# A layer norm in nine pieces on VectorE, a shorter first guess of its root, and a buffer of its own for the unsplit messages

### What is the reference?

```python
# layer 0, per label d of 4: mean over the neighbours, then a gated unit
agg = einsum('dbmn,bnh->bmdh', mask / (count + 1e-8), hid)
out = relu(agg @ Wd.T + bd)
r, z = sigmoid(out @ Wri.T + hid @ Wrh.T + ..), sigmoid(out @ Wzi.T + hid @ Wzh.T + ..)
n = tanh(out @ Wni.T + bni + r * (hid @ Wnh.T + bnh))
x = layer_norm((1 - z) * n + z * hid)
# layers 1a, 1b, 2, 3: masked attention, a projection, the residual, a norm
x = layer_norm(x + softmax(mask(q @ k.T)) @ v @ W)
layer_norm(x) = (x - mean) / sqrt(var + 1e-5) * gamma + beta
```

### Which lines change?

Four things are edited. The norm's small steps become numbered pieces, 0 to 9, grouped into nine steps of VectorE's order (`LN`), followed by a step that computes the shift and scales the rows; the placing program may put other steps between any two. The first guess of the root is one instruction, `-0.5 * v + 0x5F3759DF` on the bits, in place of a shift and a second instruction. The unsplit messages get memory of their own. The wait for the output store moves from the product that writes them to the step that scales the rows of norm 0 (and to the rare branch for labels above 1). The order of all engines, and the fillers, are placed anew by the same program.

```diff
+LN = [[0, 1], [2], [3], [4], [5], [6], [7], [8], [9]]
+LN_US = (0.27, 0.08, 0.08, 0.08, 0.08, 0.16, 0.08, 0.16, 0.08, 0.08)
...
-    def norm(layer):
+    def norm(layer, *needs):
+        for n, piece in enumerate(LN):
+            us = sum(LN_US[i] for i in piece) + 0.12 * (len(piece) - 1) + (1.33 if layer == "0" and n == 0 else 0.0)
+            add("DVE", ("ln", layer, b, n), us, ("DVE", ("ln", layer, b, n - 1)) if n else None, *(() if n else needs), lag=0.12)
+        add("DVE", ("norm", layer, b), 0.73 + (0.26 if layer == "0" else 0.0), ("DVE", ("ln", layer, b, len(LN) - 1)),
+            old("SP", ("store", o)) if layer == "0" else None)
         add("ACT", ("norm", layer, b), 1.0, ("DVE", ("norm", layer, b)))
...
-        add("DVE", ("agg", b, ht), 0.61, ("PE", ("agg", b, ht)), old("SP", ("store", o)))
+        add("DVE", ("agg", b, ht), 0.61, ("PE", ("agg", b, ht)))
...
-    add("DVE", ("norm", "0", b), 4.99, ("PE", ("lt", b, 1)))
-    norm("0")
+    norm("0", ("PE", ("lt", b, 1)))
...
-        add("DVE", ("norm", layer, b), 3.28)
         norm(layer)
...
-            flt.append(sb(f"unsplit{s}", [P, DT, N], F32, xi_at)[0])
+            flt.append(new(f"unsplit{s}", [P, DT, N], F32))
...
-                    link(nc.vector.tensor_single_scalar(t.bitcast(I32), v.bitcast(I32), 1, ALU.logical_shift_right))
-                    link(nc.vector.tensor_scalar(y.bitcast(I32), t.bitcast(I32), -1.0, float(0x5F3759DF), ALU.mult, ALU.add))
...
+                def ln_piece(layer, b, i):
+                    s = slot(b)
                     v, y, t, g = var[:, s, :], rstd[:, s, :], nt_[:, s, :], std[:, s, :]
+                    dve.wait_ge(chain, ln_at[layer, b])
+                    if i == 0:
+                        for it in range(NT):
+                            a = nc.vector.bn_aggr(mv[:, s, it, :], stats[:, s, it, :])
+                    elif i == 1:
+                        a = nc.vector.tensor_scalar_add(v, mv[:, s, :, 1], LN_EPS)
+                    elif i == 2:
+                        a = nc.vector.tensor_scalar(y.bitcast(I32), v.bitcast(I32), -0.5, float(0x5F3759DF), ALU.mult, ALU.add)
+                    elif i == 3:
+                        a = nc.vector.tensor_mul(g, v, y)
+                    elif i in (4, 6, 8):
+                        a = nc.vector.scalar_tensor_tensor(out=t, in0=g, scalar=-0.5, in1=y, op0=ALU.mult, op1=ALU.mult)
+                    else:
+                        if i < 9:
                             nc.vector.scalar_tensor_tensor(out=g, in0=t, scalar=1.5, in1=g, op0=ALU.add, op1=ALU.mult)
+                        a = nc.vector.scalar_tensor_tensor(out=y, in0=t, scalar=1.5, in1=y, op0=ALU.add, op1=ALU.mult)
+                    ln_at[layer, b] = mark(a)
...
                     elif kind == "agg":
                         _, b, ht = k
                         dve.wait_ge(rcs.sem, rcs.at(("rc", b, NT - 1)))
-                        if b >= SLOTS:
-                            dve.wait_ge(stored[slot(b)], 16 * uses(b - SLOTS))
                         dve.wait_ge(g_ready.sem, g_ready.at(k))
...
                     elif kind == "norm":
...
                         if layer == "0":
-                            dve.wait_ge(lo.sem, lo.at(("wd", b, DT - 1)))
...
-                            layer_norm(s, lambda it: combined(b, it))
+                            if b >= SLOTS:
+                                dve.wait_ge(stored[s], 16 * uses(b - SLOTS))
+                            apply_norm(layer, b, lambda it: combined(b, it))
```

More of the change, by code:

```diff
@@ L91, in old @@
         return (engine, step) if b >= SLOTS else None
-    def norm(layer):
+    o = b - SLOTS
+    def norm(layer, *needs):
[4 more added lines that the diff above has]
+            old("SP", ("store", o)) if layer == "0" else None)
         add("ACT", ("norm", layer, b), 1.0, ("DVE", ("norm", layer, b)))
-    o = b - SLOTS
     used = old("PE", ("ov", o, HEADS - 1, 1))
@@ L231, in parts_of @@
         add("DVE", ("y", b, ip), 1.5 if ip else 1.9, ("PE", ("y", b, ip)), ("Pool", ("affine", "2", b)))
-    add("DVE", ("norm", "3", b), 3.28)
     norm("3")
@@ L1037, in _ @@
             def _(dve):
-                links = [0]
+                links, ln_at = [0], {}
                 def link(ins):
@@ L1069, in summed @@
                     moments(s, 2 * ip + 1, xi[s][:, 2 * ip + 1, :])
[L1071 to L1077, removed]
-                    v, y, t, g = var[:, s, :], rstd[:, s, :], nt_[:, s, :], std[:, s, :]
-                    link(nc.vector.tensor_scalar_add(v, mv[:, s, :, 1], LN_EPS))
-                    link(nc.vector.tensor_single_scalar(t.bitcast(I32), v.bitcast(I32), 1, ALU.logical_shift_right))
-                    link(nc.vector.tensor_scalar(y.bitcast(I32), t.bitcast(I32), -1.0, float(0x5F3759DF), ALU.mult, ALU.add))
[L1084 to L1087, removed]
-                            nc.vector.scalar_tensor_tensor(out=g, in0=t, scalar=1.5, in1=g, op0=ALU.add, op1=ALU.mult)
-                        link(nc.vector.scalar_tensor_tensor(out=y, in0=t, scalar=1.5, in1=y, op0=ALU.add, op1=ALU.mult))
@@ L1090, in layer_norm, with apply_norm @@
+                def apply_norm(layer, b, src):
+                    s = slot(b)
+                    y = rstd[:, s, :]
+                    dve.wait_ge(chain, ln_at[layer, b])
                     nc.vector.scalar_tensor_tensor(out=shift[:, s, :], in0=mv[:, s, :, 0], scalar=-1.0, in1=y,
@@ L1180, in _ @@
                                                        op0=ALU.mult, op1=ALU.add).then_inc(dve_gru.sem, 1)
+                    elif kind == "ln":
+                        _, layer, b, n = k
+                        if layer == "0" and n == 0:
+                            for it in range(NT):
+                                if it % 2 == 0:
+                                    dve.wait_ge(g_ready.sem, g_ready.at(("lt", b, it // 2)))
+                                moments(slot(b), it, combined(b, it))
+                            ln_at[layer, b] = links[0]
+                        for i in LN[n]:
+                            ln_piece(layer, b, i)
                     elif kind == "norm":
@@ L1184, in _ @@
                         if layer == "0":
-                            dve.wait_ge(lo.sem, lo.at(("wd", b, DT - 1)))
[L1186 to L1189, removed]
-                            layer_norm(s, lambda it: combined(b, it))
+                            if b >= SLOTS:
+                                dve.wait_ge(stored[s], 16 * uses(b - SLOTS))
+                            apply_norm(layer, b, lambda it: combined(b, it))
                         else:
-                            layer_norm(s, lambda it: xi[s][:, it, :])
+                            apply_norm(layer, b, lambda it: xi[s][:, it, :])
                     elif kind == "wd":
@@ L1264, in _ @@
                         summed(k, b, ip, nan_[:, s, :])
+                        ln_at["3", b] = links[0]
             @block.tensor
```

### What does the profiler show before the change?

How to read it: one execution, slowest core, us unless ns; L and a number is a source line. 1 busy time by engine, 2 the same in 40 slices (tenths; PEclk the granted TensorE clock), 3 DMA queues, 4 the chain that set the end, 5 groups by cost and what they waited for, 6 DMA issues and landing times.

```text
span 2676.9 us, 44142 instructions
## 1 busy us (share of the span) xinstructions
PE 2463.3 (92%) x15172; PEld 2097.4 (78%) x15172; DVE 2063.0 (77%) x5413; ACT 1540.2 (58%) x3347; POOL 499.5 (19%) x255
## 2 busy tenths in 40 slices
PE   5999999998999989999899998999999999999997
PEld 3888777877788877888778887788877888778875
DVE  5677977788778887778777787777877878778886
ACT  3456764476544764448654486545774457734675
POOL 1221122111222111221121201222012210123101
PEclk7999999999999999999999999999999999999999
DMA  5001320013100221002310022100211013110111
GB/s 173 1 1 36 74 58 9 1 48 74 46 9 1 56 69 43 9 4 53 79 40 1 13 47 77 41 1 20 70 49 39 1 30 71 44 33 1 30 46 36
DMA packets 76103, 102.70 MB, mean 38 GB/s; under 512 B 13792, under 2 KB 46560, under 8 KB 75488
## 3 DMA queue, kind: packets, MB, share of 16 engines
q1 hardware_dynamic: 58976, 82.91, 11.0%
q0 software_dynamic: 16896, 16.78, 4.2%
HBM read 57.69 MB, written 8.39 MB: 25 GB/s over the span
## 4 chain that ended last, share of the span: by engine, by line
PE 57%; DVE 29%; issue 6%; ACT 4%; DMA 2%; SPq 1%; POOL 0%; POOLq 0%; DVEq 0%; ACTq 0%
PE group_bank L1300 36%; PE scores_bank L1300 8%; PE transposed_bank L1306 8%; DVE probsT_low L1225 4%; DVE probs L1218 4%; DVE ln_stats L1054 3%; DVE x_nodes L1060 2%; PE group_bank L1411 2%; DVE one_over_count L1130 2%; DVE q_low L1206 1%; PE group_bank L1381 1%; DVE ln_newton L1086 1%; DVE x_nodes L1093 1%; PE group_bank L1306 1%; DVE xT_low L1204 1%
## 5 line engine op out<-in xcount | busy, mean ns | idle before, releaser
L1008 ACT ACTIVATE probs<-probs,negated_row_max 128x512 f32<-128x512 f32 x704 | 509.5, 725 | 174.0 <-DVE negated_row_max L1218 172.6
L1218 DVE CUSTOM_DVE_ANT_0 probs<-scores_bank,mask_bias 128x512 f32<-128x512 f32 x704 | 469.3, 684 | 113.1 <-PE scores_bank L1300 68.2
L1225 DVE TENSOR_TENSOR probsT_low<-transposed_bank,probsT_high 128x512 fp32r<-128x512 f32 x704 | 469.2, 684 | 53.3 <-ACT probsT_high L1016 51.4
L1016 ACT CAST probsT_high<-transposed_bank 128x512 fp32r<-128x512 f32 x704 | 396.2, 585 | 117.1 <-PE transposed_bank L1306 111.8
L1306 PE MATMUL transposed_bank<-identity,probs 128*128 128x128 f32 x2816 | 406.2, 275 | 29.0 <-DVE probsT_low L1225 20.2
L1306 PEld LDWEIGHTS transposed_bank<-identity,probs 128*128 128x128 f32 x2816 | 321.8, 141 | 105.5 <-issue 42.2
L946 POOL TENSOR_TENSOR x_nodes<-x_nodes,rows_replicated 128x1024 f32<-128x1024 f32 x80 | 191.6, 2395 | 1058.5 <-PE group_bank L1411 776.3
L1300 PE MATMUL group_bank<-probsT_low,v 128*128 128x256 f32 x1024 | 278.1, 304 | 7.0 <-DVE take_more L1135 3.7
L1300 PE MATMUL group_bank<-probsT_high,v 128*128 128x256 f32 x1024 | 257.4, 284 | 0.0
L1300 PE MATMUL scores_bank<-stack_k,stack_q 96*128 96x512 f32 x512 | 202.4, 449 | 28.2 <-DMA stack_k<-q_high 12.9
L1300 PE MATMUL group_bank<-v_low,probsT_high 128*128 128x256 f32 x768 | 218.8, 285 | 6.7 <-DVE probsT_low L1225 6.7
(11 more groups left out here) (180 smaller groups left out, 5542.7 us busy)
## 6 DMA issues: line engine op xcount, KB each, us to landing
x_unsplit<-in_x SPq DMA_DIRECT2D x16, 512.0 KB, 4.1
x_features<-in_xT SPq DMA_DIRECT2D x16, 512.0 KB, 4.9
labels_T<-in_adjT POOLq DMA_DIRECT2D x16, 512.0 KB, 5.8
mask_bias<-in_adj POOLq DMA_DIRECT2D x16, 512.0 KB, 6.0
stack_q<-q_high SPq DMA_DIRECT2D x128, 64.0 KB, 2.0
stack_k<-q_high SPq DMA_DIRECT2D x128, 64.0 KB, 2.0
stack_q<-xT_high SPq DMA_DIRECT2D x128, 64.0 KB, 2.0
stack_k<-xT_high SPq DMA_DIRECT2D x128, 64.0 KB, 2.0
```

The lines of the kernel that those rows point to most:

```text
L1008: nc.scalar.activation(ring(k), ring(k), ACT.Exp, bias=nmax[:, shift_col(k)], scale=-1.0, accum_out=rsum[:, slot(u[1]), u[2], it:it + 1]). ...
L1016: nc.scalar.copy(pth[slot(u[1])][:, :, it * P:(it + 1) * P], turned(k).rearrange("p (j i) -> p j i", j=NT)).then_inc(pt_hi.sem, 1)
L1218: nc.vector.tensor_tensor_reduce(out=ring(k), in0=psS[:, n % 2, :], in1=mbias[slot(b)][:, it, :], scale=1.0, scalar=HIGHEST, op0=ALU.add, ...
L1225: nc.vector.tensor_sub(ptl[slot(u[1])][:, :, o], turned(k).rearrange("p (j i) -> p j i", j=NT), f32(pth[slot(u[1])][:, :, o])).then_inc(pt ...
```

### How long did it take before?

| | before |
|---|---|
| median of 3 runs (lowest to highest) | 2677.7 us (2666.39 to 2683.73) |
| profiled execution, its span | 2678.83 us, 2676.9 us |
| PE busy | 2463.3 us (92%) |
| of it fillers, L1351 into the three banks | 85.6 + 83.4 + 76.0 us |
| DVE busy | 2063.0 us (77%) |
| ACT busy | 1540.2 us (58%) |
| chain that ended last | PE 57%, DVE 29%, issue 6%, ACT 4% |
| mean granted clock of TensorE | 0.979 of full |

### What was expected?

The prediction took a stall in VectorE's fixed order, not matmul work, to bound both places of the change. Its terms, 30 (buffer) + 5 (dropped shift) + 11 us (filled boundaries), made 46 us, so 2632 us, between 2600 and 2668.

### What happened to the run time?

The edit saved 3.4% of the run time.

The changed kernel takes 2582.5 us (median of 4 runs, 2580.1 to 2584.2) against 2676.0 us (median of 4, one more than in the table before). The ratio is 0.9661 with a 95% interval of 0.9640 to 0.9682, so the kernel is 3.4% faster, 93.5 us.

A forecast was written before the change was run, and what follows sets the result against it.

The forecast's parts named there:

- The direction and the place: At both places of the change a stall in VectorE's fixed order bounds, not matmul work; faster by over 1%: chance 0.74.
- the buffer 30 us: Ahead of the unsplit messages' product: own memory removes the wait for the output store, winning 30 of 34.9 us.
- The unnamed wait: VectorE's waits ahead of the messages' product for nothing the profile names: 7 times, 34.9 us, one of 5.15 us.
- the norm 16 us: In the 80 norms: 5 us from the dropped shift plus 11 us from steps placed at boundaries between pieces.
- the dropped instruction: Root's first guess in each of 80 norms: the dropped shift saves 0.20 us each, 16 us, counted as 5 us.
- latency hidden in boundaries: Eight boundaries per norm: placed steps hide up to 0.12 us each, 77 us in all; half filled, counted as 11 us.
- steps that feed TensorE earlier while the norm ends later: At a norm's end: TensorE's wait of 1.50 us may grow or shrink through placed steps; no term in the sum.
- The strongest counter-case: Score steps placed ahead of norm pieces end 80 norms 1.2 us later: 96 us lost, 2728 us; slower by over 1%: chance 0.06.

### Why was the prediction right in its direction and wrong in its size?

The prediction put 2632 us, between 2600 and 2668; the kernel took 2582.5 us against 2676.0. The main cause of the 93.5 us is that other steps run between the pieces of VectorE's norms and feed TensorE, in an order placed with the buffer free of the store. With the changed kernel's order kept on every engine and only each norm's pieces run together, the kernel took 2649 instead of 2582.5 us: 66.5 us, 71% of the gain, hang on the grouping itself (63 us by the ratios to the kernel before, 0.9896 with an interval of 0.9876 to 0.9915 and 0.9661 with 0.9640 to 0.9682). 30 us of that lie in the 16 norms that end the first layer: with their pieces alone run together the kernel took 2612.7 us.

The direction and the place were read rightly: fillers and idle time of TensorE behind VectorE's fixed order were there to be won, and 80 of the 94 us by which the profiled execution got shorter came out of them (23 us of idle time, 57 us of fillers).

The prediction gave the buffer 30 us, because VectorE stood still for 34.9 us ahead of the messages' product. This term was too large for the buffer alone. Beside 2674.5 us of the kernel before in the same runs, it took 2657.4 us with the buffer alone and the old order, 17 us less, and 2668.0 us with the list placed anew for the buffer, 6.5 us less. The unnamed wait was gone in both, but TensorE was held up elsewhere: in the old order by the fillers placed for the wait, 16 of them for 3.81 us after the product had started, and in the new one at and behind the norms' ends, where its waits for the scaled nodes grew from 29.9 to 38.4 us and those for the low part of their transpose (`xT_low`) from 6.9 to 23.9 us.

The prediction gave the norm 16 us, 5 for the dropped instruction and 11 for latency hidden in boundaries, taken at 0.12 us each and at VectorE's share of the chain, 29%. This is the step that failed. The number of filled boundaries was not far off: it took half of 640 as filled, and the list fills 268 (of 720, with the one ahead of the scaling). The price was: running the pieces together costs 66.5 us, while the hidden latency is 268 x 0.12 = 32 us of VectorE, 29% of it 9 us. Without the buffer, too, pieces and guess won 32 us (2642.2 beside 2674.5 us), twice the 16.

What a filled boundary is worth is not VectorE's 0.12 us but the wait that it spares TensorE. In 7 of the 16 norms that end the first layer, TensorE waited 0.61 us for VectorE to take the other graph's scores with steps between the pieces, and 2.34 us without; in the 3.9 us after the longer wait its granted clock was 0.56 to 0.68 of full, mostly at 1.2 GHz, and after the shorter one 1.00, at 2.4 GHz. Over the run with the pieces together it was idle for 44.7 us more, and busy for 16.0 us more with the same instructions. The prediction named just this effect, steps that feed TensorE earlier while the norm ends later, and left it at zero since it could go either way.

The prediction also added the parts as if each were worth the same without the other. Pieces and guess without the buffer took 2642.2 us (1.3% less than before), the buffer alone 2668.0 us (0.3% less), both 2582.5 us (3.4% less): 1.7%, some 47 us, came only with both, and the prediction had no term for them. Why they need both is not shown. What is seen is that without the buffer the pieces still stood behind the store: VectorE waited 47.0 us for nothing that the profile names ahead of the product, where it had been 34.9 us. The product's earlier place is not the answer by itself. In the changed kernel the next graph's product runs between two pieces of the last norm of the graph whose store it used to wait for, 18.7 us ahead of that store's issue, where before it ran 3.2 us behind it; but with the buffer alone it ran 11.9 us ahead, and with the buffer and the norm's small steps as one piece 19.5 us ahead, and those kernels took 2668.0 and 2669.0 us. That a forecast of 46 us lies near the sum of the parts alone, 32 and 6.5 us, is luck: each of its terms is off by more than ten.

The strongest counter-case, each norm ending two steps later and 96 us lost on the path, did come in part: a norm 0 in the middle of the run takes 4.1 us from `ln_var` to the end of its last small step where it took 2.3 us. The price that was feared did not follow: TensorE had the other graph's scores meanwhile, and its wait at that norm's end was 0.42 us where it had been 1.50 us.

What stays open: each new list differs in more than the part that was changed, and the old and the new order with the buffer alone differ by some 10 us, so the 47 us that the parts win only together carry an uncertainty of that kind; the 66.5 us do not, as no list was placed anew for them. They may hold a cost of their own, that an order made for nine pieces is run with one; a list placed for one piece was slower still, 2669.0 against 2649.0 us. In that list two small instructions in each of 7 norms met GpSimd's passes while TensorE waited, 26 us in all. The share of the one-step guess was not isolated within the changed order; in the list for one piece it showed no gain (2669.0 us, against 2668.0 us with the buffer alone).

### What carries over to other kernels?

Where two chains of work share an engine with a fixed order, a run of short dependent instructions should be offered to the placing program as separate steps: what this wins is read from the other engine that starves meanwhile (its waits, its fillers, its clock), not from the latency that is hidden. Try the split and the buffers that would keep useful steps out of its gaps together, and not only one by one: here they won 1.3% and 0.3% alone and 3.4% together. To tell grouping from a new order, keep the order and change the grouping alone.

### What did the runs show of the hardware?

A small dependent VectorE instruction of 128x4 elements starts 0.20 us after its predecessor (1118.40 and 1118.60 us in the kernel before), and a step that does not depend on it starts 0.07 to 0.08 us after it starts (1119.20 and 1119.28 us there, 1088.51 and 1088.58 us in the kernel after). The Trainium skill, "VectorE: DVE Perf Modes", section "The DRAIN you can't avoid", says that the gap between two VectorE instructions cannot be skipped by leaving out semaphores, and that in its measurement the semaphore cost nothing extra. It also says that a next instruction that is not held back starts earlier. For such short instructions the traces here agree with the second and not with the first: without the wait the next one starts 0.12 us earlier.

With the norm's small steps as one piece, a 128x4 instruction on VectorE took 1.92 us and another 2.19 us instead of 0.17 us when it started inside a GpSimd pass over 128x1024 elements, and each ended when its pass did (1109.63 and 1109.60 us, 1112.05 and 1112.03 us). One of the two has a single tile as its input. The Trainium skill, "SBUF — State Buffer", section "Who interferes with whom", describes a port pair that the two engines share and that the one which issues first holds for its whole instruction, the other being blocked. These rows agree.

After a wait of TensorE of 2.34 us that followed fillers, its granted clock was 0.56 to 0.68 over the next 3.9 us, so mostly 1.2 GHz, in seven places of the run with the pieces together; after one of 0.61 us at the same seven places of the changed kernel it was 1.00, 2.4 GHz.
